# Two layers of attention and MLP on one core: the order of work in the second attention and at stage borders is changed

## The chip, the cores and the metric

The kernel runs on one core of a Trainium2 chip. The metric is the time of one execution in microseconds (us), taken on the device. The kernel before takes 2997.68 us, the median of three runs (2996.82 to 3000.85).

A core has five engines, each with its own program that it works off in order: TensorE (PE in the profile, with PEld for its weight loads), VectorE (DVE), ScalarE (ACT), GpSimd (POOL) and SyncE (SP). They meet through semaphores: an instruction waits until a semaphore has reached a number, and increments another when it is done. SBUF is the on-chip memory of 128 partitions, PSUM the memory of 8 banks into which TensorE writes its products.

## The reference

Eight sequences of 512 tokens with 512 channels in fp32 pass two layers. Abridged:

```python
# layer 0: one head, condition from t and c
a1, g1, be1, a2, g2, be2 = split(concat(t, c) @ Wc + bc, 6)
h = layernorm(x, ln1_g, ln1_b) * (1 + g1) + be1
Q, K, V = h @ Wq + bq, h @ Wk + bk, h @ Wv + bv
x = x + a1 * (softmax(Q @ K.T / sqrt(512)) @ V)
h = layernorm(x, ln2_g, ln2_b) * (1 + g2) + be2
x = x + a2 * gelu(gelu(h @ W1 + b1) @ W2 + b2)         # hidden width 2048
# layer 1: 16 heads of 32, rotary positions, condition from t
shift_msa, scale_msa, gate_msa, shift_mlp, scale_mlp, gate_mlp = split(silu(t) @ ada_W + ada_b, 6)
xn = layernorm(x, norm1_g, norm1_b) * (1 + scale_msa) + shift_msa
q, k, v = heads(xn @ Wq), heads(xn @ Wk), heads(xn @ Wv)
q, k = rope(q), rope(k)
x = x + gate_msa * ((softmax(q @ k.T * 32**-0.5) @ v) @ Wo)
xn = layernorm(x, norm2_g, norm2_b) * (1 + scale_mlp) + shift_mlp
x = x + gate_mlp * (gelu(xn @ W1) @ W2)
```

## The kernel before

**Stages.** The work goes in four stages, each over all eight sequences: PA (layer 0 attention), PB (layer 0 MLP), PC (layer 1 attention), PD (layer 1 MLP). For every engine there is one function per stage. The first and the last sequence are written out, the six between run as a hardware loop with the same body, so what is written in a body stands in every sequence. Nothing schedules: the order of the lines is the order on the engine.

**Products.** Where fp32 accuracy is wanted, both operands are split into a high and a low half, and one product is three matmuls (L1096, L1097, L1098). Whoever makes an operand therefore does it in two steps: the high half on ScalarE (L946 for the input of a stage, L995 for the hidden layer, L1037 for normalised attention), the low half on VectorE (L658, L758, L846).

**The second attention.** A sequence has 16 steps c. Step c belongs to head group g = c // 4 (four heads) and token tile t = c % 4. On TensorE a step holds, in this order:

1. the scores of the next group, only to find their row maxima (L1355);
2. the first half of one "unit", a 128x512 projection or output product, into PSUM bank 7 (6 matmuls);
3. the transposed scores of this group with the row maxima subtracted by a further matmul (L1366, L1369);
4. the second half of the unit;
5. `attend(c - 1)`, the value product of the step before (L1383), which sums the four tiles of a group up in bank 6;
6. at t = 1 the denominators of the group before (L1390), in steps 5 and 6 the transposition of two tiles each of the next sequence's normalised input (L1148), at t = 3 the transposition of the row maxima (L1396).

The units come in a fixed order: V2, Q2, K2, V3, Q3, K3, O0, O1, O2, Q4, K4, O3, Q5, K5, V4, V5 (the O units and the numbers below 4 belong to earlier work, those from 4 on to the next sequence). Six banks of PSUM serve as three pairs in a ring: scores, transposed scores, denominators and transpositions take the next pair in the order of `ring_order`, and each waits in `pair_free` until the pair's content of three entries before was read.

**The other engines in a step.** VectorE takes two row maxima (L814), at t = 3 their negation (L820), then what the step holds: layer norm of the next sequence (L635 to L652), the low halves, and at the end of the step the reader of the unit: the rotation for Q and K (L803, L804), the gate for O (L829). Bank 7 is free for the next unit once that reader is done. It also inverts the denominators (L836) and normalises a group's output (L841). ScalarE takes two exponentials (L1047) and, at set steps, the evacuation of a group's output (L1026, at t = 1 ahead of the exponentials), of the denominators (L1031, at t = 2 ahead of the exponentials), of V units (L1016), of the transposed maxima (L1021) and of the transposed input (L937). GpSimd sums the probabilities (L519), finishes the rope (L507, L509) and adds residuals (L490). SyncE stores the evacuated denominators, reloads them in a compact form and reloads the inverses as rows.

The body of VectorE shows how it stands: after the maxima come the parts that belong to a step,

```python
                    if c == 8:
                        normalise(n, 0)
                        split_x(seq(*nxt), range(2, KC))
                    if c == 12:
                        normalise(n, 1)
                    if c == 13:
                        low(n, 1)
```

and behind them the unit's reader (`gated` or `rotate`).

**Borders.** In PB the second gelu of a sequence's branch stands at the end of ScalarE's body, ahead of the next sequence's first hidden tiles. PC begins on TensorE with a wait for constants that VectorE sets (L792 to L794), and with a rope on GpSimd. It ends with the denominators of the last group, whose sums are GpSimd's, and then the output product.

## Time and profile before

| | |
|---|---|
| median of three runs | 2997.68 us (2996.82 to 3000.85) |
| profiled execution | 2997.23 us, its span 2995.4 us |
| granted TensorE clock, mean | 0.989 |
| TensorE busy | 2855.5 us, 95% of the span |
| VectorE, ScalarE, GpSimd busy | 1270.3, 950.4, 871.2 us |
| PA | 0 to 529 us, TensorE busy 504.88 |
| PB | 529 to 1264 us, TensorE busy 721.74 |
| PC | 1264 to 2266 us, TensorE busy 912.66 |
| PD | 2266 to 2995 us, TensorE busy 716.26 |

The page counts an engine as busy while an instruction is worked on. Matmuls overlap by design, so the start of one to the start of the next tells more than the length of one. A clock of 1.00 is full speed. In rows in order of time, the bracket at the end tells how long the engine idled before the row and what ended that.

### The profile page before, as it was taken

To read this page: it belongs to the slowest core of one execution; us is meant where nothing else is said; L and a number is where in the kernel's file an instruction comes from. 1 tells how busy PE (TensorE), PEld (TensorE's weight loads), DVE (VectorE), ACT (ScalarE), POOL (GpSimd) and SP (SyncE) were. 2 spreads that over 40 slices of the span, in tenths; PEclk is the share of its full clock that TensorE was granted. 3 is DMA by queue.
4 is the path that set the end of the run, shared out by engine and by line. 5 is a ranking of instruction groups with operands and counts; after the bars stand their busy time and mean duration, and the time that the engine had idled before them with its cause. 6 is when DMAs were issued, how large, how long until landed. Compare 5 with 4: busy or idle time off the path is not lost.

```text
span 2995.4 us, 38774 instructions
## 1 busy us (share of the span) xinstructions
PE 2855.5 (95%) x14525; PEld 2024.9 (68%) x14525; DVE 1270.3 (42%) x1910; ACT 950.4 (32%) x1415; POOL 871.2 (29%) x521
## 2 busy tenths in 40 slices
PE   7999999999999999988999999999979999999998
PEld 5888887788888888743444444444437888888887
DVE  5444544532222222455666566666664222122121
ACT  1232232233323333324333433334342222222221
POOL 0010000011101111056676767676771000000000
PEclk9999999999999999999999999999999999999999
DMA  5312113411011111110011010110114110111100
GB/s 201 134 46 91 46 46 119 141 53 46 8 38 46 46 46 49 53 46 26 9 57 39 25 53 11 53 57 7 57 54 131 67 46 2 44 46 46 46 32 15
DMA packets 107148, 162.72 MB, mean 54 GB/s; under 512 B 17488, under 2 KB 34104, under 8 KB 107080
## 3 DMA queue, kind: packets, MB, share of 16 engines
q1 hardware_dynamic: 107080, 161.80, 15.8%
q8 instruction: 45, 0.74, 0.1%
q14 instruction: 23, 0.19, 0.0%
HBM read 127.62 MB, written 33.88 MB: 54 GB/s over the span
## 4 chain that ended last, share of the span: by engine, by line
PE 85%; DVE 6%; issue 4%; ACT 2%; DMA 1%; POOL 1%; SPq 0%; DVEq 0%; ACTq 0%; POOLq 0%
PE psum L1096 24%; PE psum L1098 22%; PE psum L1097 22%; PE psum L1366 4%; PE psum L1355 4%; PE psum L1383 3%; PE psum L1148 2%; DVE work L652 1%; DVE row_max_heads L814 1%; PE psum L1369 1%; PE psum L1390 1%; DVE pe_operands L758 1%; PE psum L1120 1%; ACT work L937 1%; ACT pe_operands L995 0%
## 5 line engine op out<-in xcount | busy, mean ns | idle before, releaser
L1096 PE MATMUL psum<-pe_operands 128*128 128x512 f32 x3200 | 1290.1, 403 | 60.0 <-DVE work L804 26.6
L1098 PE MATMUL psum<-pe_operands 128*128 128x512 f32 x3200 | 1253.1, 392 | 0.0
L1097 PE MATMUL psum<-pe_operands 128*128 128x512 f32 x3200 | 1252.5, 391 | 0.0
L1096 PEld LDWEIGHTS psum<-pe_operands 128*128 128x128 f32 x3200 | 603.2, 188 | 359.2 <-issue 151.4
L1098 PEld LDWEIGHTS psum<-pe_operands 128*128 128x128 f32 x3200 | 603.2, 189 | 130.1
L1097 PEld LDWEIGHTS psum<-pe_operands 128*128 128x128 f32 x3200 | 604.5, 189 | 114.7
L758 DVE TENSOR_TENSOR pe_operands<-work,pe_operands 128x512 fp32r<-128x512 f32 x256 | 187.6, 733 | 1012.8 <-ACT pe_operands L995 1012.8
L814 DVE TENSOR_REDUCE row_max_heads<-psum 128x2 f32<-128x1024 f32 x256 | 300.5, 1215 | 229.7 <-PE psum L1355 229.5
L1047 ACT ACTIVATE probabilities_T<-psum 128x1024 f32<-128x1024 f32 x256 | 248.3, 1023 | 460.1 <-PE psum L1369 435.4
L490 POOL TENSOR_TENSOR work<-work 128x512 f32<-128x512 f32 x128 | 170.8, 1353 | 736.2 <-DVE work L785 403.5
L519 POOL TENSOR_TENSOR probability_sums<-probability_sums,probabilities_T 128x1024 f32<-128x1024 f32 x128 | 307.2, 2428 | 9.1 <-ACT probabilities_T L1047 9.1
L475 POOL TENSOR_TENSOR rstd<-var_eps,minus_half 128x4 f32<-128x4 f32 x32 | 33.3, 1042 | 738.7 <-DVE var_eps L643 738.7
L992 ACT ACTIVATE work<-psum 128x512 f32<-128x512 f32 x128 | 76.5, 598 | 470.2 <-PE psum L1098 470.2
L992 ACT ACTIVATE work<-psum,vectors_T 128x512 f32<-128x512 f32 x128 | 88.1, 688 | 424.2 <-PE psum L1098 424.2
L1355 PE MATMUL psum<-rotated_qk 32*128 32x512 f32 x1024 | 147.4, 645 | 23.9 <-issue 15.6
L995 ACT ACTIVATE pe_operands<-work 128x512 fp32r<-128x512 f32 x256 | 161.9, 632 | 8.1
L1366 PE MATMUL psum<-rotated_qk 32*128 32x512 f32 x1024 | 149.5, 654 | 14.4 <-DVE row_max_heads L814 9.0
L507 POOL TENSOR_TENSOR work<-work 128x512 f32<-128x512 f32 x64 | 86.9, 1357 | 243.2 <-DVE work L804 243.1
L486 POOL TENSOR_TENSOR work<-work 128x512 f32<-128x512 f32 x32 | 44.4, 1388 | 378.0 <-ACT work L1008 378.0
L519 POOL TENSOR_TENSOR probability_sums<-probabilities_T 128x1024 f32<-128x1024 f32 x64 | 150.8, 2379 | 8.5 <-ACT probabilities_T L1047 4.7
L937 ACT ACTIVATE work<-psum,ln_shift,ln_scale 128x512 f32<-128x512 f32 x128 | 92.7, 775 | 163.7 <-PE psum L1148 143.3
L1383 PE MATMUL psum<-probabilities_T,values 128*32 128x512 f32 x1024 | 138.1, 611 | 1.7 <-ACT probabilities_T L1047 1.0
(96 smaller groups left out, 1735.8 us busy)
## 6 DMA issues: line engine op xcount, KB each, us to landing
work<-in_x SPq DMA_DIRECT2D x16, 1024.0 KB, 6.6
work<-x_after_a SPq DMA_DIRECT2D x16, 1024.0 KB, 6.8
weight_stage<-in_W SPq DMA_DIRECT2D x64, 256.0 KB, 3.1
work<-x_after_b SPq DMA_DIRECT2D x16, 1024.0 KB, 5.7
work<-x_after_c SPq DMA_DIRECT2D x16, 1024.0 KB, 5.7
conditioning_weights<-in_Wc SPq DMA_DIRECT2D x6, 2048.0 KB, 12.5
work<-gates SPq DMA_DIRECT2D x32, 256.0 KB, 6.2
x_after_a<-work SPq DMA_DIRECT2D x8, 1024.0 KB, 4.3
```

What stands on the lines that cost most here:

```text
L490: pool.tensor_tensor(XRES[:, t], XRES[:, t], tmp[t % len(tmp)], ALU.add).then_inc(res_done, 1)
L519: pool.tensor_tensor(SUMB[:, heads], PT[:, 0, heads] if t == 1 else SUMB[:, heads], PT[:, t, heads], ALU.add).then_inc(c_s01, 1)
L758: dve.tensor_tensor(HL[j % 4], HID[j % 4], HH[j % 4].bitcast(F32), ALU.subtract).then_inc(m_lo[phase], 1)
L814: dve.reduce_max(MX1[:, g % 2, t, half], PS[:, bank:bank + 2, :], AX.X).then_inc(c_max, 1)
L992: act.activation(HID[j % 4], PS[:, 4 + j % 2, :], ACT.Gelu, bias=bias).then_inc(m_gelu[phase], 1)
L1047: act.activation(PT[:, t, 2 * pair:2 * pair + 2], PS[:, bank:bank + 2, :], ACT.Exp, scale=SCALE1).then_inc(c_exp, 1)
L1096: pe.matmul(out, xh, wh, start=start, stop=False)
L1097: pe.matmul(out, xh, wl, start=False, stop=False)
L1098: return pe.matmul(out, xl, wh, start=False, stop=stop)
L1355: mm = pe.matmul(PS[:, bank[h // 2] + h % 2, :], q[rows, P * t:P * t + P], k[rows, :], start=True, stop=True)
L1366: pe.matmul(PS[:, bank[h // 2] + h % 2, :], k[rows, P * t:P * t + P], q[rows, :], start=True, stop=False)
L1383: mm = pe.matmul(PS[HD * h:HD * h + HD, 6, :], VF[:, t, cols], PT[:, t, h], start=t == 0, stop=t == TT - 1)
```

## The change

1. TensorE: there is no value product in even steps. In odd steps two stand together, those of the two steps before. The transpositions of the next sequence's input move from steps 5 and 6 to 6 and 7.
2. ScalarE: the exponentials come first in every step; the evacuation of a group's output and that of the denominators follow them, both at t = 1. The high halves of the next input move by one step.
3. VectorE: normalisation of the next input in two parts, in steps 4 and 5; all four low halves of it in step 8; most of what stood ahead of a unit's reader now stands behind it. `low(n, 1)` stays ahead.
4. Start of PC: the wait for the constants moves to their first user; VectorE does the rope of the first unit, GpSimd that of the second.
5. End of PC: GpSimd and VectorE share the last group's sums; two hidden products of PD stand around the last denominators.
6. PB: the second gelu of a sequence's branch moves into the first two hidden tiles of the next sequence.

The core of the diff:

```diff
+X_STEPS = (6, 7)
...
-        if c in (5, 6):
-            order.append(("X", c - 5))
+        if c in X_STEPS:
+            order.append(("X", c - X_STEPS[0]))
...
+                def sum_last(t):
+
+                    heads = slice(0, 2)
+                    done = 6 * (KC * n + KC - 1)
+                    if t == 1:
+                        pool.wait_ge(c_sum, KC * n + KC - 1)
+                    pool.wait_ge(c_exp, 2 * STEPS * n + 2 * (TT * (KC - 1) + t) + 1)
+                    if t > 1:
+                        pool.wait_ge(c_s01, done + t - 1)
+                    pool.tensor_tensor(SUMB[:, heads], PT[:, 0, heads] if t == 1 else SUMB[:, heads], PT[:, t, heads], ALU.add).then_inc(c_s01, 1)
...
-                    for i in range(2):
-                        rope(i, 0)
-                        rope(i, 1)
+                    for x in range(2):
+                        rope(1, x)
...
+                    if t in (2, 3) and last and g == KC - 1:
+                        sum_last(t - 1)
...
+                def rope_first(x):
+
+                    dve.wait_ge(c_shuf, x + 1)
+                    dve.tensor_tensor(ROT[x], ROT[x], SIN_T, ALU.mult).then_inc(c_rsin, 1)
+                    dve.wait_ge(c_rsin, x + 1)
+                    dve.tensor_tensor(QK[:, 0, x], QK[:, 0, x], ROT[x], ALU.add).then_inc(c_rope, 1)
+
...
+                def sum_last(t):
+
+                    heads = slice(2, 4)
+                    if t == 1:
+                        dve.wait_ge(c_sum, KC * n + KC - 1)
+                    dve.wait_ge(c_exp, 2 * STEPS * n + 2 * (TT * (KC - 1) + t) + 2)
+                    if t > 1:
+                        dve.wait_ge(c_s01_dve, t - 1)
+                    dve.tensor_tensor(SUMB[:, heads], PT[:, 0, heads] if t == 1 else SUMB[:, heads], PT[:, t, heads], ALU.add).then_inc(c_s01_dve, 1)
...
+                    rope_first(0)
                     rotate(0, 1, 6)
+                    rope_first(1)
...
                         ln_moments(seq(*nxt), range(1))
-                    if c == 1:
-                        if not first:
-                            low(n - 1, 2)
-                        ln_moments(seq(*nxt), range(1, 2))
+                    if c == 1 and not first:
+                        low(n - 1, 2)
                     if c == 2:
-                        ln_moments(seq(*nxt), range(2, TT))
-                        ln_variance(seq(*nxt))
-                    if c == 4:
-                        ln_norm(seq(*nxt))
-                        if not first:
-                            normalise(n - 1, 3)
-                    if c == 7:
-                        split_x(seq(*nxt), range(2))
-                    if c == 8:
-                        normalise(n, 0)
-                        split_x(seq(*nxt), range(2, KC))
-                    if c == 12:
-                        normalise(n, 1)
+                        ln_moments(seq(*nxt), range(2, 3))
+                    if c in (4, 5):
+                        ln_norm(seq(*nxt), range(2 * (c - 4), 2 * (c - 3)))
                     if c == 13:
                         low(n, 1)
 
...
-                    if c == 2 and not first:
-                        invert(n - 1, 3)
+                    if c == 1:
+                        ln_moments(seq(*nxt), range(1, 2))
+                    if c == 2:
+                        if not first:
+                            invert(n - 1, 3)
+                        ln_moments(seq(*nxt), range(3, TT))
+                        ln_variance(seq(*nxt))
                     if c == 4 and not first:
+                        normalise(n - 1, 3)
+                    if c == 5 and not first:
                         low(n - 1, 3)
                     if c in (6, 10, 14):
                         invert(n, (c - 6) // TT)
+                    if c == 8:
+                        split_x(seq(*nxt))
+                        normalise(n, 0)
                     if c == 12:
+                        normalise(n, 1)
...
                     normalise(n, 2)
+                    for t in range(1, TT):
+                        sum_last(t)
                     low(n, 2)
...
+            def branch_gelu(n, tiles):
+
+                for t in tiles:
+                    act.wait_ge(tmp_rdy, TT * seq(PB, n) + t + 1)
+                    act.activation(TMP[PB][t], TMP[PB][t], ACT.Gelu).then_inc(b_gelu, 1)
...
+                    if phase == PD and first and j == 0:
+                        act.wait_ge(c_ol, KC * B)
...
+                    if phase == PD and first and j == 0:
+                        act.wait_ge(c_wo, TT * B)
                     act.activation(HH[j % 4], HID[j % 4], ACT.Identity).then_inc(m_hi[phase], 1)
+                    if phase == PB and not first and j < 2:
+                        branch_gelu(n - 1, range(2 * j, 2 * j + 2))
...
                     split_x(*nxt, (phase, n))
-                if phase == PB:
-                    for t in range(TT):
-                        act.wait_ge(tmp_rdy, TT * seq(phase, n) + t + 1)
...
+                    exponential(c, 0)
+                    exponential(c, 1)
                     if t == 1 and not (first and g == 0):
                         if g == 0:
                             evacuate_o(n - 1, KC - 1)
                         else:
                             evacuate_o(n, g - 1)
-                    if t == 2 and g > 0:
+                    if t == 1 and g > 0:
                         evacuate_sums(n, g - 1, 2 * ring_pair(("D", g - 1)))
...
-                    exponential(c, 0)
-                    exponential(c, 1)
...
-                    if c in (5, 6):
-                        evacuate_y(*nxt, range(2 * (c - 5), 2 * (c - 4)), [2 * ring_pair(("X", k // 2)) + k % 2 for k in range(KC)])
-                    if c in (6, 7):
-                        split_x(*nxt, (phase, n), range(2 * (c - 6), 2 * (c - 5)))
+                    if c in X_STEPS:
+                        evacuate_y(*nxt, range(2 * (c - X_STEPS[0]), 2 * (c - X_STEPS[0]) + 2), [2 * ring_pair(("X", k // 2)) + k % 2 for k in range(KC)])
+                    if c in (7, 8):
+                        split_x(*nxt, (phase, n), range(2 * (c - 7), 2 * (c - 6)))
...
                     evacuate_o(n, KC - 1)
+                    normalised_hi(n, 2)
                     evacuate_sums(n, KC - 1, 7)
-                    normalised_hi(n, 2)
                     normalised_hi(n, 3)
...
+                begun = 2 if first and phase == PD else 0
+                if not begun:
+                    mlp_up(phase, n, 0, first)
                 for j in range(FC):
-                    if j + 1 < FC:
-                        up(j + 1)
+                    if begun <= j + 1 < FC:
...
-                    pe.wait_ge(c_ones, 3)
...
-                    if c > 0:
+                    if t % 2:
+                        if c > 1:
+                            attend(n, c - 2)
+                        elif not first:
+                            attend(n - 1, STEPS - 1)
                         attend(n, c - 1)
-                    elif not first:
-                        attend(n - 1, STEPS - 1)
...
-                    if c in (5, 6):
-                        bank = pair_free(("X", c - 5))
-                        transpose_x(*nxt, range(2 * (c - 5), 2 * (c - 4)), (bank, bank + 1))
+                    if c in X_STEPS:
+                        x = c - X_STEPS[0]
+                        bank = pair_free(("X", x))
+                        transpose_x(*nxt, range(2 * x, 2 * x + 2), (bank, bank + 1))
...
+                    mlp_up(PD, 0, 0, True)
+                    denominators(n, KC - 1, 7)
+                    mlp_up(PD, 0, 1, True)
```

The next rows are from the programs before and after, each with its own line numbers (scores L1355 and L1403, transposed scores L1366 and L1414, value product L1383 and L1431, denominators L1390 and L1442, transposition of the input L1148 and L1194).

TensorE in the first sequence of PC, from the end of step 5's unit to the scores of step 6, before:

```order
L1383 MATMUL psum<-probabilities_T,values 32x512 [waits c_attn_evacuated,c_exp]
L1383 MATMUL psum<-probabilities_T,values 32x512 x3
L1390 MATMUL psum<-probability_sums,ones 32x512 [waits c_probs_summed,c_max]
L1390 MATMUL psum<-probability_sums,ones 32x512 x3
L1148 MATMUL psum<-identity,work 128x128 [waits ln_steps,c_exp]
L1148 MATMUL psum<-identity,work 128x128 x7
L1355 MATMUL psum<-rotated_qk 128x512 [waits c_qk_rotated,c_denominators_evacuated,c_exp]
L1355 MATMUL psum<-rotated_qk 128x512 x3
```

The same place after:

```order
L1431 MATMUL psum<-probabilities_T,values 32x512 [waits c_v_evacuated,c_exp]
L1431 MATMUL psum<-probabilities_T,values 32x512 x3
L1431 MATMUL psum<-probabilities_T,values 32x512 [waits c_attn_evacuated,c_exp]
L1431 MATMUL psum<-probabilities_T,values 32x512 x3
L1442 MATMUL psum<-probability_sums,ones 32x512 [waits c_probs_summed,c_max]
L1442 MATMUL psum<-probability_sums,ones 32x512 x3
L1403 MATMUL psum<-rotated_qk 128x512 [waits c_qk_rotated,c_exp]
L1403 MATMUL psum<-rotated_qk 128x512 x3
```

The value product that waits for the evacuated output (`c_attn_evacuated`) now stands directly behind the last value product of the group before, and the transposition has left step 5.

VectorE in the last sequence of PC, from the end of step 7 to the maxima of step 9 (L814 maximum, L658 low half of the next input, L829 gate of an O unit, L841 normalisation), before:

```order
L658 TENSOR_TENSOR pe_operands<-work,pe_operands 128x512 [waits xh_ready] x2
L829 TENSOR_TENSOR work<-psum,work 128x512 [waits residual_added,c_out_done]
L814 TENSOR_REDUCE row_max_heads<-psum 128x2 [waits c_scores,c_minus_max]
L814 TENSOR_REDUCE row_max_heads<-psum 128x2 [waits c_scores]
L841 TENSOR_TENSOR work<-work 128x512 [waits c_attn_evacuated,c_denominators_inv_rows]
L658 TENSOR_TENSOR pe_operands<-work,pe_operands 128x512 [waits xh_ready] x2
L829 TENSOR_TENSOR work<-psum,work 128x512 [waits residual_added,c_out_done]
L814 TENSOR_REDUCE row_max_heads<-psum 128x2 [waits c_scores] x2
```

After (L830 maximum, L674 low half, L845 gate, L857 normalisation):

```order
L845 TENSOR_TENSOR work<-psum,work 128x512 [waits residual_added,c_out_done]
L830 TENSOR_REDUCE row_max_heads<-psum 128x2 [waits c_scores,c_minus_max]
L830 TENSOR_REDUCE row_max_heads<-psum 128x2 [waits c_scores]
L845 TENSOR_TENSOR work<-psum,work 128x512 [waits residual_added,c_out_done]
L674 TENSOR_TENSOR pe_operands<-work,pe_operands 128x512 [waits xh_ready] x4
L857 TENSOR_TENSOR work<-work 128x512 [waits c_attn_evacuated,c_denominators_inv_rows]
L830 TENSOR_REDUCE row_max_heads<-psum 128x2 [waits c_scores] x2
```

The four low halves and the normalisation stand between the gate of step 8 and the maxima of step 9.

ScalarE in the first sequence of PC, from the end of step 12 to the exponentials of step 14 (L1047 exponential, L1026 output of a group, L1031 denominators, L1037 high half of the normalised output), before:

```order
L1037 ACTIVATE pe_operands<-work 128x512 [waits c_attn_normalised]
L1026 ACTIVATE work<-psum 128x512 [waits c_attn_lo,c_attn]
L1047 ACTIVATE probabilities_T<-psum 128x1024 [waits c_probs_summed,c_attn,c_scores_T]
L1047 ACTIVATE probabilities_T<-psum 128x1024 [waits c_scores_T]
L1037 ACTIVATE pe_operands<-work 128x512 [waits c_attn_normalised]
L1031 ACTIVATE work<-psum 128x512 [waits c_denominators_compact,c_denominators]
```

After (L1093 exponential, L1072, L1077 and L1083 the others):

```order
L1083 ACTIVATE pe_operands<-work 128x512 [waits c_attn_normalised]
L1093 ACTIVATE probabilities_T<-psum 128x1024 [waits c_probs_summed,c_attn,c_scores_T]
L1093 ACTIVATE probabilities_T<-psum 128x1024 [waits c_scores_T]
L1072 ACTIVATE work<-psum 128x512 [waits c_attn_lo,c_attn]
L1077 ACTIVATE work<-psum 128x512 [waits c_denominators_compact,c_denominators]
L1083 ACTIVATE pe_operands<-work 128x512 [waits c_attn_normalised]
```

The high half of step 13 now stands behind both evacuations, and the second of these waits for the denominators of step 13.

## Rows read from the trace of the kernel before

**Rows 1.** The page, part 1: busy us, share of span, instructions of each engine.

```profile
PE 2855.5 (95%) x14525; PEld 2024.9 (68%) x14525; DVE 1270.3 (42%) x1910; ACT 950.4 (32%) x1415; POOL 871.2 (29%) x521
```

**Rows 2.** Windows of two middle sequences: length, busy PE PEld DVE ACT POOL, clock, DMA.

```profile
1658.48:1778.06 119.58, 112.49 (x704) 53.70 (x705) 76.60 (x94) 46.96 (x60) 84.20 (x46) 1.00 0.12 38
1535.96:1658.48 122.52, 115.51 (x707) 55.08 (x707) 76.58 (x94) 46.97 (x60) 84.18 (x46) 0.97 0.11 39
```

**Rows 3.** TensorE in order of time, end of step 1 and step 2.

```profile
1670.54 1.07 PE L1383 MATMUL psum<-probabilities_T,values 128*32 128x512 f32 x8
1671.42 1.04 PE L1390 MATMUL psum<-probability_sums,ones 128*32 128x512 f32 x8
1672.39 1.14 PE L1355 MATMUL psum<-rotated_qk 32*128 32x512 f32 x8
1673.46 0.50 PE L1096 MATMUL psum<-pe_operands 128*128 128x512 f32 x1
...
1675.06 1.14 PE L1366 MATMUL psum<-rotated_qk 32*128 32x512 f32 x8
...
1676.36 0.50 PE L1096 MATMUL psum<-pe_operands 128*128 128x512 f32 x1
...
1677.92 1.07 PE L1383 MATMUL psum<-probabilities_T,values 128*32 128x512 f32 x8
```

**Rows 4.** Windows of the pairs 4-5, 6-7 and 8-9 of one sequence.

```profile
1686.84:1706.54 19.70, 15.15 (x98) 7.32 (x97) 13.26 (x16) 7.52 (x10) 13.29 (x9) 1.00 0.00 0
1706.54:1721.14 14.60, 14.60 (x93) 7.41 (x93) 8.93 (x9) 6.37 (x8) 11.54 (x6) 1.00 0.08 19
1721.14:1735.95 14.81, 14.00 (x89) 6.42 (x88) 10.92 (x13) 6.11 (x8) 6.25 (x5) 1.00 0.00 0
```

**Rows 5.** TensorE in order of time, scores behind the evacuated maxima.

```profile
1778.06 1.14 PE L1355 MATMUL psum<-rotated_qk 32*128 32x512 f32 x8 [0.79 <-ACT minus_max_rows L1021]
```

**Rows 6.** VectorE and ScalarE in order of time, steps 12 and 13.

```profile
1752.96 2.59 DVE L841 TENSOR_TENSOR work<-work 128x512 f32<-128x512 f32 x1
...
1762.06 0.63 ACT L1037 ACTIVATE pe_operands<-work 128x512 fp32r<-128x512 f32 x1
...
1762.72 0.69 DVE L846 TENSOR_TENSOR pe_operands<-work,pe_operands 128x512 fp32r<-128x512 f32 x1 [3.08 <-ACT pe_operands L1037]
1763.33 0.68 DVE L803 TENSOR_TENSOR rotated_qk<-psum,work 128x512 f32<-128x512 f32 x1
...
1763.94 0.73 DVE L804 STREAM_SHUFFLE work<-psum 128x512 f32<-128x512 f32 x1
```

**Rows 7.** TensorE and ScalarE in order of time, step 5 to step 6.

```profile
1697.14 0.50 PE L1096 MATMUL psum<-pe_operands 128*128 128x512 f32 x1 [2.63 <-DVE work L804]
...
1704.50 1.45 ACT L937 ACTIVATE work<-psum,ln_shift,ln_scale 128x512 f32<-128x512 f32 x2 [2.19 <-PE psum L1148]
...
1706.54 1.14 PE L1355 MATMUL psum<-rotated_qk 32*128 32x512 f32 x8 [1.86 <-issue]
```

**Rows 8.** VectorE in order of time, steps 7 and 8.

```profile
1718.97 3.46 DVE L658 TENSOR_TENSOR pe_operands<-work,pe_operands 128x512 fp32r<-128x512 f32 x2
...
1722.96 2.34 DVE L814 TENSOR_REDUCE row_max_heads<-psum 128x2 f32<-128x1024 f32 x2
1725.22 1.23 DVE L841 TENSOR_TENSOR work<-work 128x512 f32<-128x512 f32 x1
1726.38 1.28 DVE L658 TENSOR_TENSOR pe_operands<-work,pe_operands 128x512 fp32r<-128x512 f32 x2
```

**Rows 9.** Waits of TensorE in PB; its rows at PC's start and end.

```profile
PE psum L1096 <- DVE pe_operands L758: 8.4, 15, 0.8
...
1270.07 0.76 PE L1096 MATMUL psum<-pe_operands 128*128 128x512 f32 x1 [6.78 <-DVE ones L794]
...
1283.87 1.14 PE L1355 MATMUL psum<-rotated_qk 32*128 32x512 f32 x8 [2.76 <-POOL rotated_qk L509]
...
2252.60 1.94 PE L1390 MATMUL psum<-probability_sums,ones 128*32 128x512 f32 x8 [5.92 <-POOL probability_sums L519]
```

53 lines of the change are left out of this document (30 added, 23 removed).

## The prediction

> **What bounds the kernel now.** I first read the profile's table of busy engines: TensorE works 2855.5 us of a span of 2995.4 us, VectorE, next, 1270.3 [rows 1]. So the time is TensorE's work plus its idle time. The view of windows shows that the second attention runs at another balance: a middle sequence takes 119.58 us, with TensorE busy 112.49, VectorE 76.60 and GpSimd 84.20 [rows 2]. No engine beside TensorE is full; what costs there is an instruction that stands at the wrong place in its engine's program. I then read TensorE's rows in order of time through one step, for the distances in which a wait must be over [rows 3], and cut the sequence into pairs of steps (0 and 1, 2 and 3, ...), in which before's idle time stands almost wholly in pair 4-5: 19.70 us, 15.15 of them busy [rows 4]. Last came the waits at the stage borders.
>
> **The clock of a step.** From the starts in [rows 3]: scores to first half of the unit 1.07, unit to transposed scores 1.60, these to the second half 1.30, second half to value product 1.56, value product to denominators 0.88, denominators to the next scores 0.97. I give value product to value product 0.88 and, by the neighbouring row, value product to scores 0.97. An even step without value product then lasts 1.07+1.60+1.30+1.56 = 5.53. An odd step has 5.53+0.88+0.97 = 7.38. The two make 12.91; before, two steps with one product each make 2x(5.53+0.97) = 13.00. Pairing itself gives about 0.1 per pair, 0.8 per sequence.
>
> **What each pair of a middle sequence gains or loses** (every one contains the -0.1).
>
> *Bubble at t=1.* The product of the last tile of a group and the first of the next now stand back to back, in the same bank, with ScalarE's evacuation between them. The nearest row is the evacuation of row maxima: scores that wait for it idle 0.79 [rows 5], where the matmul's own time of 1.07 [rows 3] runs first. So 1.07+0.79 = 1.86 in place of 0.88: +0.98, in pairs 0-1, 4-5, 8-9 and 12-13. Below this it can't go while one bank serves; before, a whole step lay between them. Pair 0-1: +0.9.
>
> *Bank 7 behind a shorter even step.* Rotations (0.68+0.73 [rows 6]) read the unit's only bank. The unit ends at 5.53, the rotation about 0.2 later plus 1.41, at 7.2; the next unit wants to begin at 5.53+1.07 = 6.6. The value product that covered this is gone: +0.6 in pairs 2-3, 10-11 and 12-13. Pairs 2-3 and 10-11: about +0.6 and +0.5.
>
> *Pair 4-5.* Before waits 2.63 for the rotation, which stood behind 4 normalisations, and 1.86 ahead of step 6, behind the evacuation of the transposed tiles, 1.45 on ScalarE [rows 7]. Of the first 1.23 stays (0.6 of the bank, and the two normalisations still ahead of it, as an estimate 0.6), the second goes, and the first transposition, about 1.0, moves to step 6. -1.40-1.86-1.0+0.98-0.1 = -3.4.
>
> *Pair 6-7.* It receives that transposition (+1.0). The second one now stands in step 7 with the transposed row maxima behind it; ScalarE evacuates the maxima first, then the two tiles (1.45), and the scores of step 8 want the tiles' banks. The wait of 0.79 behind the maxima [rows 5] is here followed by the 1.45 of [rows 7], less 0.15 of overlap: 2.1. Sum +3.0.
>
> *Pair 8-9.* VectorE now has, between the gate of O2 and the first maximum of step 9, four splits and a normalisation. Unit O2 ends at 5.6, gate 0.6, splits 2x1.28, normalisation 1.16, maximum 1.2 [rows 8]: 11.1. The transposed scores of step 9 wait for this maximum and stand at 5.53+1.07+1.60 = 8.2. Wait 2.8 at most, I take 2.6; before's idle 0.81 there (14.81 less 14.00, [rows 4]) goes: -0.81+0.98-0.1+2.6 = +2.7. With a normalisation of 2.59 [rows 6] it is 1.4 more, with splits at 3.46 for two [rows 8] up to 4.4.
>
> *Pair 12-13.* The same with rotation 1.41, normalisation 1.2 and the low half 0.69: 5.6+1.41+1.2+0.69+1.2 = 10.1 against 8.2+0.6: 1.3 at most; I take 0.9. 0.98-0.1+0.6+0.9 = +2.4. With the normalisation at 2.59 [rows 6], 1.4 more.
>
> *Pair 14-15.* In step 13 VectorE's rotation of K5 still stands behind a low half that waits for ScalarE's high half. That one now stands behind both evacuations of that step, the second after the denominators: these start at 5.53+1.86+0.88 = 8.27, end at 9.3, evacuation 0.6, high half 0.63, low half 0.69, rotation 1.41 [rows 6]: 12.6. The unit of step 14 wants bank 7 at 9.24+1.07 = 10.3: wait 2.3, +2.1 net of pairing and of slack in my starts.
>
> Sum: 0.9+0.6-3.4+3.0+2.7+0.5+2.4+2.1 = +8.8 per middle sequence (119.6 to 128.4), with bounds of +4 (the three waits on VectorE's order half as long) and +11.6 (the normalisation twice at 2.59). Six of them: +52.8. SP's store and reload of the denominators follow the evacuation of the sums, which runs, as before, directly behind the denominators: nothing there.
>
> *First and last sequence.* The first has no earlier group, so no bubble in step 1: +7.5 (5 to 9). The last has fewer units to wait for and a new tail: its 5.92 for GpSimd's sums [rows 9] is shared between two engines, and two products of the next stage fill it; but VectorE's share stands behind a normalisation that waits for its rows from memory. I take +3 (-3 to +5).
>
> *Borders of stage two.* The gelu of a branch leaves the border for the next body: waits of TensorE for the low halves of hidden total 8.4 in 15, up to 0.8 each [rows 9]. Seven borders: -5.5 (-8.4 to 0; ScalarE has the room for four 0.6 us instructions in the first two steps).
>
> *Start of the second attention.* TensorE's 6.78 for the constant ones [rows 9] is no longer asked there. VectorE's splits still come first, and the rope on VectorE shortens the wait of 2.76 that follows [rows 9]: -7, between 0 and -9.5.
>
> All: 52.8+7.5+3-5.5-7 = +50.8. The profiled execution took 2997.23 us (span 2995.4, the rest outside it), the median of the runs is 2997.68; so 3048.
>
> **Two rules weighed.** The change of form between a value product (128x32) and the products (128x128) costs what [rows 3] show: 12.91 against 13.00 per pair. The Trainium skill, "TensorEngine Tiling (Array Packing)", section "Key Properties", says that changing the tiling mode drains TensorE. By rows the most that can hide there is the first product's 0.50 less the distance of 1.56/6 = 0.26 at which the six of a half follow each other [rows 3]: 0.24, and twice that per pair, 0.48 in place of 0.1. That is rival E.
>
> VectorE's normalisation takes 1.16 to the next instruction at 1725 us and 2.59 at 1752, two splits 1.28 or 3.46 [rows 6, 8]. The Trainium skill, "SBUF — State Buffer", section "Who interferes with whom", says that a VectorE instruction with two SBUF inputs and a GpSimd instruction that reads SBUF take a shared port in turn, each for its whole length. Both prices then depend on where GpSimd's sums stand; the high ones are rival C below.
>
> **Rivals.**
> *A, faster.* VectorE has finished the reordered work before TensorE asks. Then in a middle sequence: pairing -0.8, bubbles +3.9, pair 4-5 loses all of 2.63 and 1.86, pair 8-9 its 0.81, pair 14-15 its 0.8: -3.0. Six -18, first and last -5, borders -12.5: 2962. It decides at the first maximum of step 9: over before 8.2 us in its pair and A holds. For it: VectorE is busy 64% only, and before's largest wait is one of order. Against: splits and gate alone fill the time until 8.8.
> *B, clock.* In two of six middle sequences the granted clock fell below full speed: 122.52 us against 119.58 at a mean of 0.97 [rows 2]. Now waits of 2 us and more stand in three places; were it to fall in the other four, 4x2.9 = +12: 3060.
> *C, long prices.* The normalisation at 2.59 in pairs 8-9 and 12-13, +2.8 per middle sequence, +17: 3065.
> *D, half.* Half of the waits in pairs 6-7, 8-9, 12-13, 14-15 (7.9: 2.1, 2.6, 0.9 and 2.3) don't occur: -4 x 6.5 = -26: 3022.
> *E, drain.* The pairing gives 0.38 more in 8 pairs of 8 sequences, -24: 3024. For it: nothing but the busy 0.50 of the first product; against: the distances of [rows 3].
>
> **How the numbers follow.** Main case 0.46 (own range 3030 to 3060), A 0.10, B 0.13, C 0.13, D 0.13, E 0.05. About 0.2% (6 us) can be told from no change. Faster by more: A, 0.10. Within: the low edge of D, 0.04. Slower: 0.86. The range from 3005 to 3075 leaves out A and the extremes of B and C together.
>
> **What would show it.** A view of pairs in a middle sequence: 4-5 about 16.3, 6-7 about 17.6, 8-9 about 17.5, 14-15 about 16.7. In TensorE's waits: 0.8 to 1.0 for ScalarE's evacuation between the value products at t=1; a wait of about 2.1 ahead of the scores of step 8; about 2.8 for a row maximum in step 9; 2.3 for a rotation in step 14. The wait for the ones absent at the start of the stage, 0.8 absent at stage two's borders. I am wrong if the pairs 8-9 and 14-15 stay at their length of before, or if the bubble is under 0.5: the evacuation would then be hidden by something I don't see.

## The result: slower by 2.7%, as forecast in direction, more than forecast in size

The changed kernel takes 3080.35 us in the median (3076.89 to 3084.43, 4 runs) beside 2999.26 for the kernel before, a ratio of 1.0271 with an interval of 1.0253 to 1.0289. Forecast were 3048 us, with a range up to 3075. So +81 came in place of +51, and the range missed it.

The profiled execution took 3076.89 us, its span is 3075.1. Part 1 of the page, to be held against [rows 1]:

```profile
PE 2874.8 (93%) x14525; PEld 2043.5 (66%) x14525; DVE 1228.7 (40%) x1917; ACT 951.1 (31%) x1415; POOL 861.5 (28%) x514
```

TensorE has as many instructions as before and is busy 19.3 us longer; the rest of the 79.7 us between the spans is idle time. That the same matmuls are busy longer suggests that some ran at a lower clock; the granted clock of the span fell from 0.989 to 0.982.

**By stage.** I read the starts of the sequences off the scores in TensorE's rows. From one span to the other: the first attention, which the change doesn't touch, -2.9 us; its MLP (PB) -7.0; the start of the second attention to the first scores of step 0, -1.1; the first sequence +8.0 (115.7 to 123.7); the six middle ones +72.6 (723.6 to 796.2); the last sequence with the last stage +10.1. Nine tenths lie in the middle sequences.

**A middle sequence in pairs of steps**, after (the fourth sequence, from step 0 to step 15; columns as in [rows 2, 4]):

```profile
1676.83:1691.87 15.04, 14.12 (x89) 6.53 (x89) 8.42 (x11) 5.48 (x7) 3.97 (x3) 1.00 0.00 0
1691.87:1706.79 14.92, 13.54 (x88) 6.66 (x84) 9.18 (x17) 4.96 (x6) 12.79 (x8) 1.00 0.06 19
1706.79:1722.45 15.66, 14.15 (x90) 6.52 (x89) 11.82 (x16) 5.70 (x7) 10.32 (x7) 1.00 0.00 0
1722.45:1739.78 17.33, 15.23 (x104) 8.46 (x101) 6.44 (x8) 8.00 (x11) 16.26 (x9) 1.00 0.05 16
1739.78:1761.14 21.36, 17.45 (x88) 8.03 (x89) 10.75 (x13) 6.41 (x9) 4.80 (x4) 0.84 0.00 0
1761.14:1774.99 13.85, 13.49 (x88) 6.67 (x85) 7.01 (x10) 4.47 (x5) 11.80 (x7) 1.00 0.08 20
1774.99:1792.07 17.08, 14.16 (x90) 6.51 (x89) 8.23 (x9) 5.59 (x7) 9.69 (x6) 1.00 0.42 138
1792.07:1810.03 17.96, 14.96 (x89) 7.51 (x85) 6.88 (x10) 6.68 (x9) 14.51 (x8) 0.90 0.24 74
```

| pair | before | forecast | after |
|---|---|---|---|
| 0-1 | 13.92 | 14.8 | 15.04 |
| 2-3 | 14.45 | 15.05 | 14.92 |
| 4-5 | 19.70 | 16.3 | 15.66 |
| 6-7 | 14.60 | 17.6 | 17.33 |
| 8-9 | 14.81 | 17.5 | 21.36 |
| 10-11 | 13.56 | 14.1 | 13.85 |
| 12-13 | 13.95 | 16.35 | 17.08 |
| 14-15 | 14.60 | 16.7 | 17.96 |
| sum | 119.6 | 128.4 | 133.2 |

Two pairs stand out against the forecast, 8-9 by 3.9 and 14-15 by 1.3, and the column of the granted clock tells most of why: 0.84 and 0.90 there, 1.00 everywhere else. Three short windows at those places (same columns):

```profile
1739.78:1744.00 4.22, 4.22 (x15) 2.14 (x16) 2.36 (x2) 0.90 (x2) 1.04 (x1) 0.60 0.00 0
...
1753.03:1757.34 4.31, 4.31 (x18) 2.34 (x19) 1.08 (x1) 1.94 (x2) 0.00 (x0) 0.63 0.00 0
...
1795.41:1798.27 2.86, 2.85 (x6) 1.82 (x6) 2.35 (x3) 0.00 (x0) 2.75 (x3) 0.50 0.01 1
```

In the third TensorE runs at half speed all through: the six matmuls of half a unit take 2.86 us there, 1.60 in [rows 3]. What stood ahead of the three, in order of time, with the other waits that the forecast had named:

```profile
1690.01 1.07 PE L1431 MATMUL psum<-probabilities_T,values 128*32 128x512 f32 x8 [0.89 <-ACT work L1072]
...
1739.78 1.48 PE L1403 MATMUL psum<-rotated_qk 32*128 32x512 f32 x8 [2.10 <-ACT work L973]
...
1750.09 0.50 PE L1142 MATMUL psum<-pe_operands 128*128 128x512 f32 x1 [0.71 <-DVE pe_operands L674]
1753.03 1.14 PE L1414 MATMUL psum<-rotated_qk 32*128 32x512 f32 x8 [1.98 <-DVE row_max_heads L830]
...
1785.43 1.14 PE L1414 MATMUL psum<-rotated_qk 32*128 32x512 f32 x8 [1.75 <-DVE row_max_heads L830]
...
1795.41 0.80 PE L1142 MATMUL psum<-pe_operands 128*128 128x512 f32 x1 [2.21 <-DVE work L820]
```

The waits stand where the forecast put them and are about as long: 0.89 for the bubble, 2.10 in step 8 (2.1 named), 1.98 with two shorter ones of the same VectorE chain in step 9 (2.6 taken), 1.75 in step 13 (0.9 taken), 2.21 in step 14 (2.3 named). In this sequence half the clock comes behind 2.10, 1.98 and 2.21; behind 1.75 it does not.

**What a fall costs** is read from sequences of this same kernel. In the second sequence the wait of 2.21 in step 14 stands too, the clock stays, and the pair takes 16.63; where it falls, 17.96.

```profile
1530.27 0.50 PE L1142 MATMUL psum<-pe_operands 128*128 128x512 f32 x1 [2.21 <-DVE work L820]
...
1526.92:1543.55 16.63, 13.61 (x88) 6.67 (x85) 8.30 (x10) 6.68 (x9) 13.18 (x7) 1.00 0.31 102
```

Pair 8-9 takes 19.89 there, with one fall, and 21.36 with two. So 1.33 and 1.47. Over the six sequences there are 11 falls in pair 8-9 and 5 in pair 14-15: 11 x 1.47 + 5 x 1.33 = 22.8 us. In the trace of before there were four (pairs 4-5 and 6-7 at 21.15 and 16.08 in place of 19.70 and 14.60, in two sequences), 5.8 us. Without falls a middle sequence would be (796.2 - 22.8)/6 = 128.9 us after and 119.6 before: +9.3, where 8.8 was forecast.

**Start and end of the second attention.** TensorE's rows at the start, after (to be held against [rows 9]), and VectorE's in between:

```profile
1256.13 0.76 PE L1142 MATMUL psum<-pe_operands 128*128 128x512 f32 x1 [2.78 <-DVE pe_operands L674]
...
1262.17 1.52 DVE L867 TENSOR_TENSOR work<-work 128x512 f32<-128x512 f32 x1
1263.72 1.67 DVE L869 TENSOR_TENSOR rotated_qk<-rotated_qk,work 128x512 f32<-128x512 f32 x1
...
1270.23 2.09 PE L1403 MATMUL psum<-rotated_qk 32*128 32x512 f32 x8 [4.26 <-DVE rotated_qk L869]
```

The wait of 6.78 for the ones is gone, but 2.78 for the split input remain and the wait for the rope grew from 2.76 to 4.26: VectorE's four rope instructions take 1.52 to 1.74 each and stand one behind the other. The first scores come 3.7 us earlier than before, counted from the end of PB (16.9 against 20.6 us): the two waits are 2.5 us shorter together, and TensorE's work between them 1.2, at a granted clock of 0.87 in place of 0.75. Then the clock takes back 2.6 of it. From those scores to step 0, after and then before:

```profile
1270.23:1289.45 19.22, 16.46 (x72) 9.72 (x73) 11.94 (x15) 1.19 (x2) 6.11 (x5) 0.84 0.49 177
```

```profile
1283.87:1300.47 16.60, 13.84 (x72) 8.33 (x72) 10.83 (x12) 1.19 (x2) 4.95 (x4) 0.97 0.40 142
```

In the last sequence the wait of step 9 is longer than in the middle, as no unit of a next sequence stands ahead of it on TensorE; the wait for the last sums shrank from 5.92 [rows 9] to 3.03:

```profile
2285.12 2.09 PE L1414 MATMUL psum<-rotated_qk 32*128 32x512 f32 x8 [5.01 <-DVE row_max_heads L830]
...
2332.72 1.06 PE L1442 MATMUL psum<-probability_sums,ones 128*32 128x512 f32 x8 [3.03 <-DVE probability_sums L879]
```

### The profile page after: what moved, and what is told of

Its sections match the earlier page's. It is cut to its first block, busy times and chain, and to the rows that moved or that the text cites. A ratio compares the mean times of both kernels' runs of the same rounds, so it can differ in the third digit from the quotient of the medians.

```text
span 3075.1 us, 38771 instructions
## 1 busy us (share of the span) xinstructions
PE 2874.8 (93%) x14525; PEld 2043.5 (66%) x14525; DVE 1228.7 (40%) x1917; ACT 951.1 (31%) x1415; POOL 861.5 (28%) x514
## 4 chain that ended last, share of the span: by engine, by line
PE 84%; DVE 7%; issue 3%; ACT 3%; DMA 2%; SPq 0%; POOL 0%; DVEq 0%; ACTq 0%; POOLq 0%
PE psum L1142 24%; PE psum L1144 22%; PE psum L1143 22%; PE psum L1414 4%; PE psum L1431 4%; PE psum L1403 3%; DVE row_max_heads L830 2%; PE psum L1194 1%; PE psum L1417 1%; PE psum L1442 1%; DVE work L820 1%; ACT work L973 1%; DVE pe_operands L674 1%; ACT work L1072 1%; DVE work L668 1%
## 5 line engine op out<-in xcount | busy, mean ns | idle before, releaser
L830 DVE TENSOR_REDUCE row_max_heads<-psum 128x2 f32<-128x1024 f32 x256 | 300.5, 1215 | 274.8 <-PE psum L1403 274.7
L1093 ACT ACTIVATE probabilities_T<-psum 128x1024 f32<-128x1024 f32 x256 | 248.3, 1022 | 502.6 <-PE psum L1417 502.6
L532 POOL TENSOR_TENSOR probability_sums<-probability_sums,probabilities_T 128x1024 f32<-128x1024 f32 x124 | 292.6, 2388 | 3.9 <-ACT probabilities_T L1093 3.9
L1414 PE MATMUL psum<-rotated_qk 32*128 32x512 f32 x1024 | 150.7, 658 | 50.3 <-DVE row_max_heads L830 42.9
L1403 PE MATMUL psum<-rotated_qk 32*128 32x512 f32 x1024 | 151.0, 659 | 29.9 <-ACT work L973 12.6
L1041 ACT ACTIVATE pe_operands<-work 128x512 fp32r<-128x512 f32 x256 | 161.9, 632 | 10.1 <-PE psum L1144 2.0
L1431 PE MATMUL psum<-probabilities_T,values 128*32 128x512 f32 x1024 | 131.0, 606 | 26.5 <-ACT work L1072 26.4
```

Of the source, the lines that this page charges most:

```text
L532: pool.tensor_tensor(SUMB[:, heads], PT[:, 0, heads] if t == 1 else SUMB[:, heads], PT[:, t, heads], ALU.add).then_inc(c_s01, 1)
L830: dve.reduce_max(MX1[:, g % 2, t, half], PS[:, bank:bank + 2, :], AX.X).then_inc(c_max, 1)
L1093: act.activation(PT[:, t, 2 * pair:2 * pair + 2], PS[:, bank:bank + 2, :], ACT.Exp, scale=SCALE1).then_inc(c_exp, 1)
L1403: mm = pe.matmul(PS[:, bank[h // 2] + h % 2, :], q[rows, P * t:P * t + P], k[rows, :], start=True, stop=True)
L1414: pe.matmul(PS[:, bank[h // 2] + h % 2, :], k[rows, P * t:P * t + P], q[rows, :], start=True, stop=False)
L1431: mm = pe.matmul(PS[HD * h:HD * h + HD, 6, :], VF[:, t, cols], PT[:, t, h], start=t == 0, stop=t == TT - 1)
```

## Experiments

Twelve kernels were run; the kernel before, run beside them, took 2998.6 to 3000.4 us. The first five start from the changed kernel. The question of the first four is whether what exceeded the forecast is the clock behind the waits (theory T) or the waits alone (rival W).

**ScalarE empties the input's banks first (step 7).**

```diff
-                    evacuate_m(g + 1)        # at t == 3
-                    evacuate_y(...)          # at c in X_STEPS
+                    evacuate_y(...)
+                    evacuate_m(g + 1)
```

> The changed kernel with one edit: in step 7 ScalarE evacuates the two transposed input tiles before the row maxima. The wait ahead of the scores of step 8 shrinks from 2.10 to about 1.4 us (evacuation 1.45 behind the transposition, less what lies beside the transposition of the maxima). Theory T: the stretch behind it then stays at full clock, which gives 1.55 more: -(0.7+1.55) x 8 = -18: about 3062 us. Rival W: -0.7 x 8 = -6: about 3075 us.

Measured: 3061.28 us, 19 below the changed kernel, near T's 3062. The wait ahead of step 8, and pair 8-9 with its clock:

```profile
1735.98 1.14 PE L1403 MATMUL psum<-rotated_qk 32*128 32x512 f32 x8 [1.01 <-ACT work L973]
...
1735.98:1755.92 19.94, 16.05 (x89) 7.16 (x90) 10.74 (x13) 6.90 (x10) 5.86 (x5) 0.91 0.00 0
```

The scores behind 1.01 us of wait take 1.14, not 1.48. Pair 6-7 lost 1.1 us, the wait itself; pair 8-9 lost 1.42 (21.36 to 19.94), in which nothing but the clock had changed: its own waits are still 0.40, 0.71 and 1.97. W fails: it had 3075. That T's number is met so well is in part luck. Over the six middle sequences pair 6-7 gave 6.5 us and pair 8-9 gave 7.4, but another 3.9 came from pair 14-15, which the edit doesn't touch: behind the same wait of 2.21 the clock fell in two sequences here, in five of the changed kernel.

**VectorE's low half behind the rotation (step 13).**

```diff
-                    if c == 13:
-                        low(n, 1)
                     kind, i = UNITS[c]
 ...
+                    if c == 13:
+                        low(n, 1)
```

> The changed kernel with one edit: in step 13 VectorE's low half of the second group stands behind the rotation of K5, not ahead of it. Theory T (each wait of TensorE of 2 us and more is followed by a stretch at half clock): the wait of 2.2 us ahead of step 14's unit goes, and with it the half clock of that unit (about 1.26 us), 3.4 us in each of 7 sequences, -24: about 3056 us. Rival W (what exceeded the forecast is longer waits alone, and the clock comes along): only the wait goes, 2.2 x 7 = -15: about 3065 us. In the trace: granted clock of pair 14-15 at 1.00 by T, still about 0.90 by W.

Measured: 3073.16 us; T's number failed. The wait went from the rotation to the next row maximum, which now stands behind the low half and so behind the same ScalarE instruction:

```profile
1929.58 1.96 DVE L862 TENSOR_TENSOR pe_operands<-work,pe_operands 128x512 fp32r<-128x512 f32 x1 [3.63 <-ACT pe_operands L1083]
...
1932.72 1.14 PE L1414 MATMUL psum<-rotated_qk 32*128 32x512 f32 x8 [1.78 <-DVE row_max_heads L830]
```

Pair 14-15 takes 16.2 us in three of the middle sequences and 17.6 to 17.7 in the other three: behind the same 1.78 the clock fell in one half of them. And in three of them it no longer fell in step 8, behind a wait of 2.11 that the edit had left as it was. The edit was made at the wrong end of the chain; its cause is ScalarE's order.

**ScalarE's high half ahead of the evacuations (step 13).**

```diff
-                    if c in (12, 13):
-                        normalised_hi(n, c - 12)
+                    if c == 12:
+                        normalised_hi(n, 0)
 ...
+                    if c == 13:
+                        normalised_hi(n, 1)
                     if t == 1 and g > 0:
                         evacuate_sums(n, g - 1, ...)
```

(The high half thus stands between the evacuation of the group's output and that of the denominators.)

> The changed kernel with one edit on ScalarE: in step 13 the high half of the second group stands ahead of both evacuations. The last run but one of this question moved VectorE's side and only changed which engine waits. Theory: the chain high half, low half, rotation no longer waits for the denominators; the wait of 2.21 us ahead of step 14's unit goes with its 1.33 of half clock, pair 14-15 falls from 17.96 to about 14.5 us, -3.4 in 6 sequences and 2 in the first: -22: about 3058 us. Rival: VectorE is behind anyway and a row maximum is waited for instead, as there: about 3073 us.

Measured: 3061.21 us, 19 below the changed kernel. Its pair 14-15:

```profile
1787.50:1801.83 14.33, 13.54 (x89) 6.67 (x85) 6.50 (x7) 6.16 (x8) 13.67 (x7) 1.00 0.28 94
```

3.6 us less, the wait and the half clock. Both went in all six middle sequences, so the chain that the forecast described is shown.

**The next input's way as before.**

```diff
-X_STEPS = (6, 7)
+X_STEPS = (5, 6)
-                    if c in (7, 8):         # ScalarE, high halves
+                    if c in (6, 7):
-                    if c == 8:              # VectorE, behind the unit's reader
-                        split_x(seq(*nxt))
-                        normalise(n, 0)
+                    if c == 7:              # ahead of it
+                        split_x(seq(*nxt), range(2))
+                    if c == 8:
+                        normalise(n, 0)
+                        split_x(seq(*nxt), range(2, KC))
```

> The changed kernel with the way of the next sequence's input as before: transposition in steps 5 and 6, high halves in 6 and 7, low halves two in step 7 and two in step 8 with the normalisation, ahead of the unit's reader. Theory T: the wait of 2.1 ahead of step 8 with its 1.55 of half clock goes, and in step 9 the waits of 0.40+0.71+1.98 with 1.44 of half clock; 0.8 for the gate of O2 and up to 1.9 ahead of step 6 come back: -8.2+2.7 = -5.5 in 8 sequences, -44: about 3036 us. Rival W (no gain from the clock): -5.2+2.7 = -2.5 x 8 = -20: about 3060 us.

Measured: 3032.95 us, 47 below the changed kernel, the largest single part; three moves are undone here together, and no run separates them. Pair 6-7 is back at 14.29, pair 8-9 at 15.95, both at a clock of 1.00:

```profile
1715.02:1729.31 14.29, 14.29 (x93) 7.60 (x92) 9.76 (x9) 7.62 (x10) 12.14 (x6) 1.00 0.07 20
1729.31:1745.26 15.95, 14.07 (x89) 6.51 (x88) 11.16 (x13) 6.11 (x8) 8.34 (x6) 1.00 0.00 0
```

The clock falls later instead: behind the 2.21 of step 14 in all six middle sequences (five before this edit), and behind the 1.75 of step 13 in two (none before it).

**One value product in each step.**

```diff
-                    if t % 2:
-                        if c > 1:
-                            attend(n, c - 2)
-                        elif not first:
-                            attend(n - 1, STEPS - 1)
-                        attend(n, c - 1)
+                    if c > 0:
+                        attend(n, c - 1)
+                    elif not first:
+                        attend(n - 1, STEPS - 1)
```

> The changed kernel with one edit: TensorE's value products stand one in each step again; ScalarE, VectorE and the rest stay as changed. Theory: four bubbles of 0.81 to 0.89 us (3.4 in all) and the four waits for rotations behind short even steps (0.52+0.66+0.36+0.36 = 1.9) go, the pairing's 0.8 is lost: -4.5 in each of about 7.5 sequences, -34: about 3046 us. Rival (a change of form costs a drain of 0.24, so pairing saves 3.8 per sequence): -1.5 x 7.5 = -11: about 3069 us.

Measured: 3053.96 us, 26 below the changed kernel: nearer to the theory, but not on its way. The waits for rotations went as named (pairs 2-3, 10-11 and 12-13 lost 0.87, 0.31 and 0.67 us). The bubbles stayed; ScalarE and TensorE at t = 1:

```profile
1808.87 0.60 ACT L1072 ACTIVATE work<-psum 128x512 f32<-128x512 f32 x1
...
1809.62 1.06 PE L1431 MATMUL psum<-probabilities_T,values 128*32 128x512 f32 x8 [1.17 <-ACT work L1072]
```

Now it is the evacuation that is late, because the change put it behind the two exponentials: 1.17 us in place of 0.89. Pairing needs that order, and the order costs by itself. What made the number look right is pair 8-9, 19.2 us in four of the middle sequences in place of 21.4, a drop that nobody had named. Over the six it is 12.2 of the 21.3 us that they gave: the waits for the low halves shrank there from 1.11 us to 0.19, and the clock fell seven times, not eleven.

**The pairing alone, in the kernel before.**

```diff
+                    if t % 2: ...           # the paired value products of the change
-                    evacuate_o(...)         # at t == 1, ahead of the exponentials
                     exponential(c, 0)
                     exponential(c, 1)
+                    evacuate_o(...)
```

> The kernel before with the pairing alone: two value products in every odd step, none in even ones, and ScalarE's evacuation of a group's output behind the exponentials of t = 1, which the pairing needs. Theory: bubbles of 0.85 x 4 = 3.4, waits for rotations behind shorter even steps 0.5+0.4+0.4 = 1.3 and 1.0 more in step 5, pairing -0.8: +4.9 per sequence, 7.5 sequences, +37; where the longer wait of step 5 (3.6) brings the half clock into every sequence, 4 x 2.9 = 12 more: 3036 to 3048 us. Rival (a drain is saved at each change of form, 0.48 per pair in place of 0.1): +1.9 per sequence, +14: about 3013 us.

Measured: 3051.7 us, +53, just above the theory's upper number, so the pairing in before's order costs two thirds of what the whole change costs. The wait in step 5 stands where it was named, 2.80 and not 3.6 us long, with half clock behind it; pairs 4-5 and 6-7:

```profile
1844.71 0.80 PE L1096 MATMUL psum<-pe_operands 128*128 128x512 f32 x1 [2.80 <-DVE work L804]
...
1835.24:1857.22 21.98, 16.53 (x98) 8.26 (x97) 12.41 (x16) 7.63 (x10) 14.34 (x10) 0.92 0.00 0
1857.22:1873.00 15.78, 15.78 (x92) 8.40 (x92) 9.77 (x9) 6.37 (x8) 9.84 (x5) 0.89 0.07 18
```

The clock falls in both pairs in all six middle sequences here, where before had it in two.

**The gelu at the border of PB, in the kernel before.**

```diff
                     act.activation(HH[j % 4], HID[j % 4], ACT.Identity)...
+                    if phase == PB and not first and j < 2:
+                        branch_gelu(n - 1, range(2 * j, 2 * j + 2))
```

> The kernel before with one edit: the second gelu of a branch in stage two stands in the first two hidden tiles of the next sequence. Theory: seven waits of 0.69 to 0.80 us at the borders go and, as between the two traces, about 7 us in all: about 2992 us. Rival: ScalarE's gelu delays the first hidden tiles by as much: 2999 us.

Measured: 2992.25 us beside 2998.55, ratio 0.9971 (0.9962 to 0.998): the theory's -7. The waits of [rows 9], 8.4 us in 15, are now, in that kernel's stretch:

```profile
PE psum L1102 <- DVE pe_operands L758: 4.3, 9, 1.1
```

**The denominators evacuated at t = 1, in the kernel before.**

```diff
-                    if t == 2 and g > 0:
-                        evacuate_sums(...)
                     exponential(c, 0)
                     exponential(c, 1)
+                    if t == 1 and g > 0:
+                        evacuate_sums(...)
```

> The kernel before with one edit: ScalarE evacuates the denominators at t = 1 behind the exponentials, not at t = 2 ahead of them. Theory: the wait of 1.86 us ahead of step 6, which is for the evacuation behind the two transposed tiles, goes in 8 sequences, and a smaller one elsewhere comes not: -14: about 2985 us. Rival: the same banks are then waited for in the transposed scores of step 6, for the transposed tiles: -3: about 2996 us.

Measured: 3010.89 us, ratio 1.003 (1.0016 to 1.0045): slower, where both expectations had it faster or equal. The wait of 1.86 in step 6 [rows 7] did go. A new one came in step 14; ScalarE, VectorE and TensorE there:

```profile
1765.84 0.60 ACT L1031 ACTIVATE work<-psum 128x512 f32<-128x512 f32 x1 [1.51 <-PE psum L1390]
1766.33 0.62 ACT L1037 ACTIVATE pe_operands<-work 128x512 fp32r<-128x512 f32 x1
...
1766.98 0.69 DVE L846 TENSOR_TENSOR pe_operands<-work,pe_operands 128x512 fp32r<-128x512 f32 x1 [5.18 <-ACT pe_operands L1037]
...
1768.98 0.57 PE L1096 MATMUL psum<-pe_operands 128*128 128x512 f32 x1 [2.22 <-DVE work L804]
```

It is the wait of pair 14-15 in the changed kernel, reproduced by one moved instruction: the high half behind the denominators, VectorE idle for 5.18 us, the rotation behind it, TensorE idle for 2.22. That pair grew from 14.6 to 18.2 us in five of the six middle sequences, and to 16.6 in the sixth, where the clock stayed. The clock also fell behind the wait of step 5 in five of the six, where before had it in two, though that wait is as long as before (2.6 to 2.7 us). I had worked this chain out for the changed kernel and overlooked that this edit contains it.

**The normalisation in two parts, in the kernel before.**

```diff
-                    if c == 4:
-                        ln_norm(seq(*nxt))
-                        if not first:
-                            normalise(n - 1, 3)
+                    if c in (4, 5):
+                        ln_norm(seq(*nxt), range(2 * (c - 4), 2 * (c - 3)))
 ...
                     if c == 4 and not first:
+                        normalise(n - 1, 3)
+                    if c == 5 and not first:
                         low(n - 1, 3)
```

> The kernel before with one edit: VectorE's normalisation of the next input is split over steps 4 and 5, and the last group's normalisation of the sequence before stands behind the rotation of Q3, its low half in step 5. Theory: the wait of 2.63 us in step 5 shrinks to about 1.0, and the clock no longer falls behind it (2.9 us in two sequences): -1.6 x 8 - 6 = -19: about 2980 us. Rival: the two normalisations of step 5 hold back the rotation of K3 as much as before held that of Q3: 0: 2999 us.

Measured: 2990.48 us, ratio 0.9969 (0.9958 to 0.9979): -8 where -19 was expected. Pair 4-5 shrank to 18.2 us as expected. But the clock's fall didn't go away; it moved to the next wait. The scores of step 6, and pair 6-7 with its clock:

```profile
1814.45 1.14 PE L1355 MATMUL psum<-rotated_qk 32*128 32x512 f32 x8 [1.85 <-issue]
...
1814.45:1830.55 16.10, 16.10 (x92) 8.39 (x92) 8.90 (x9) 6.37 (x8) 11.85 (x6) 0.89 0.06 17
```

Pair 6-7 takes 16.1 in four of the six middle sequences, 14.6 in the others.

**The changed kernel with three parts undone.** Single value products, the next input's way as before and the high half ahead, all three diffs above together.

> The changed kernel with three of its parts undone: value products one in each step, the next input's way as before, the high half of step 13 ahead of the evacuations; the rest of its order on VectorE, ScalarE and at the borders stays. Theory (the parts add): a middle sequence 125.9 - 4.4 - 3.4 = 118.1 us against 120.6 before in the mean, borders -8, so 2999 - 15 - 8: about 2976 us, faster than the kernel before. Rival (each part hides another's wait): no better than before, 2999 us or more.

Measured: 2993.34 us, ratio 0.9978 (0.9969 to 0.9988): a little faster than before, 17 us short of the sum of the parts. The middle sequence is at full clock:

```profile
1651.37:1772.22 120.85, 112.72 (x704) 53.97 (x705) 76.20 (x94) 46.87 (x60) 84.54 (x46) 1.00 0.12 38
```

What stays is ScalarE's evacuation behind the exponentials (20 waits of up to 1.2 us over five sequences, 23.1 us in all). The parts don't add: with the value products alone again, that order is the cost.

**A better kernel.** From the kernel before: the gelu, the normalisation in two parts and the denominators at t = 1 as in the diffs above, with the high half of step 13 ahead of them.

> The kernel before with three parts of the change that paid in the trace: the branch's gelu in the next sequence's first tiles, the normalisation of the next input split over steps 4 and 5, and the denominators evacuated at t = 1, here with the high half of step 13 ahead of them. Theory: pair 4-5 from 19.7 to 16.4 us, no wait of 1.8 us or more left in a middle sequence and so no half clock in it: 116.3 us against 120.6 in the mean, -26; -6 in the first and last, -6 at the borders: about 2961 us. Rival: the transposed scores of step 6 wait for the transposed tiles instead, the clock falls as before: about 2985 us.

Measured: 2958.84 us, ratio 0.9864 (0.9848 to 0.9881). A middle sequence takes 116.16 us in the mean of the six, against 116.3 expected, and none of the six shows a fall of the clock. ScalarE evacuates a group's output ahead of the exponentials here, as before, and no middle sequence waits for it.

**With the moments behind the reader and the ones asked for later.**

```diff
-                        ln_moments(seq(*nxt), range(1, 2))      # c == 1, ahead of the unit's reader
 ...
-                        ln_moments(seq(*nxt), range(2, TT))     # c == 2, ahead of it
-                        ln_variance(seq(*nxt))
+                        ln_moments(seq(*nxt), range(2, 3))
 ...
+                        ln_moments(seq(*nxt), range(1, 2))      # c == 1, behind the unit's reader
 ...
+                        ln_moments(seq(*nxt), range(3, TT))     # c == 2, behind it
+                        ln_variance(seq(*nxt))
-                    pe.wait_ge(c_ones, 3)                       # PE, ahead of unit Q0
+                    pe.wait_ge(c_ones, 3)                       # ahead of transpose_m(0)
```

> As the run before it, with two parts more: the moments of the next input stand behind the unit's reader in steps 1 and 2, as in the change, and the wait for the ones at the start of the second attention stands ahead of the transposition. Theory: pair 2-3 shrinks by 0.4 us (as in the run with single value products), -3 in all; the start gains 3.7 at the first scores, of which part is given back to the clock, -2 to -4: about 2955 us. Rival: as long as the run before it.

Measured: 2951.97 us, ratio 0.9833 (0.9816 to 0.9849) against before, so faster than both kernels of this study. Its middle sequence:

```profile
1638.87:1753.80 114.93, 112.41 (x704) 53.65 (x705) 75.11 (x94) 47.09 (x60) 84.68 (x46) 1.00 0.13 40
```

TensorE idles 2.5 of 114.9 us, where before it idled 7.1 of 119.6 [rows 2]. The number came out a little better than expected, but by another way. Of the 7.5 us that the six middle sequences gave against the run before, 2.1 stand in pair 2-3, as expected, and nearly all the rest in pair 4-5, where the wait of step 5 shrank from 1.13 to 0.25; nobody had named that. The start of the second attention, which was to gain 2 to 4, lost 2.8: from the end of PB to step 0 it takes 40.3 us here, 37.5 in the run before. The wait for the ones is gone, and TensorE waits behind it instead, for the rope of GpSimd, which adds the residuals of the last sequence of PB first:

```profile
1278.67 2.09 PE L1365 MATMUL psum<-rotated_qk 32*128 32x512 f32 x8 [8.72 <-POOL rotated_qk L509]
```

## Why the prediction was right and where it was wrong

*The sum of the waits* held, in part by errors that cancel. Forecast +8.8 us per middle sequence, measured +9.3 once the half clock is taken out. The bubble (0.89 to 0.81 us of idle time, 0.79 named), the wait of step 8, that of step 9 and that of step 14 stand where they were named; the experiments shortened the second and removed the last two, the bubble they didn't remove. Two terms were too small: pair 12-13 (+3.1, not +2.4, for a wait of 1.75 taken as 0.9), and in pair 8-9 I priced the row maximum but not that unit Q4 itself waits for the low halves (0.40 and 0.71). Against them stands pair 4-5, which came out 0.6 shorter than forecast (15.66, not 16.3): the wait in step 5 is 0.66, where 1.23 was taken, and the 0.6 for the two normalisations didn't occur. Two small slips bear on nothing: pair 4-5 of before holds 4.6 of the 7.1 us of idle time and not almost all of it, and the wait of step 9 came to 2.9 at most by its own sum, not 2.8.

*The step that failed is the clock.* The main case let TensorE stay at full clock in every sequence but the two of before, although it put waits of more than 2 us in three places. It came as rival B, with 0.13, and even there the price was wrong in kind: four more sequences at 2.9 us each, one price per sequence. What the runs show is a price per fall, 1.33 to 1.47 each, with up to three falls per sequence: 22.8 us in the six middle sequences against 5.8 before. These +17 are more than half of the 30 us that were missing; the rest stands mainly in the last sequence with the last stage (7.1 beyond the forecast) and in the start (5.9). That it was the clock, and not longer waits, is shown by pair 8-9 of the run with ScalarE's other order (21.36 to 19.94 with that pair's own waits unchanged) and by pair 14-15 of the changed kernel (16.63 in one sequence, 17.96 in another, with the same wait).

*The start of the second attention* was forecast at -7 and gave -1.1. The wait for the ones was hidden by the next ones, as the lower bound said: the rope on VectorE was priced at nothing, and its four instructions took 1.52 to 1.74 us. A normalisation of that size takes 0.67 to 0.69 in most places of the same trace. GpSimd added residuals in the same stretch, with instructions of 1.3 to 1.7 us. The Trainium skill, "SBUF — State Buffer", section "Who interferes with whom", says that a VectorE instruction with two SBUF inputs and a GpSimd instruction that reads SBUF take a shared port in turn; the durations agree with that, and no run here separates it. The rest went to the clock. Where the wait for the ones alone was moved, without the rope, in the last of the better kernels, the idle time only moved behind it, to the wait of 8.72 for GpSimd's rope: 40.3 us from the end of PB to step 0, against 37.5 without that move.

*The last sequence* was forecast at +3 and gave +10.1 with the stage behind it. Of this 6.8 stand in pair 8-9 (13.4 to 20.2 us): step 9's wait is 5.01 there, as the four low halves together took 3.55 us, and the clock fell behind it. The rest was not followed further.

*PB* was forecast at -5.5, gave -7.0 between the traces and -6.3 alone.

*Rival E* (a drain saved with each change of form) is out. Pair 10-11 holds the paired form with one short wait: 13.49 us busy of 13.85, where before it was 13.56 busy; a saving of 0.07, near the 0.1 taken from [rows 3] and far from 0.48. The Trainium skill, "TensorEngine Tiling (Array Packing)", section "Key Properties", says that a change of tiling mode drains TensorE; whatever that costs here, this pairing gave back no more than the 0.07.

*Rivals A and D* needed VectorE or ScalarE to be done in time; the waits show that they weren't. *C* wasn't met: the two normalisations took 0.68 and 0.67 us, less than the 1.2 of the sum; longer were the low half of pair 12-13 (1.78, priced 0.69) and the four splits of pair 8-9 (3.58, priced 2.56). With the clock taken out, pair 8-9 is about 18.4 us.
